# The last stage dissolved: all shared-expert groups in the routing stage, the weighted sum inside the expert stage

### What does this kernel compute?

```
x = x + scan_layer(layernorm(x))            # x: (8, 1024, 256), so 8192 tokens; untouched by the change
xt = layernorm(x).reshape(8192, 256)
scores = softmax(xt @ gate_w.T)             # 15 experts
topk_w, topk_idx = top_k(scores, 3); topk_w /= sum(topk_w) + 1e-20
for each chosen expert e (F = 256):         # h: 512 wide, x half and gate half
    yexp[e] = (gelu(h[..., F:]) * h[..., :F] * mult[e]) @ fc2_w[e].T + fc2_b[e]
y  = sum over the 3 choices of topk_w * yexp
ys = (gelu(gs) * xs * s_mult) @ s_fc2_w.T + s_fc2_b      # shared expert, FS = 512, every token
out = x + y + ys
```

### What was edited?

The shared expert runs for all 16 groups in the routing stage (64 slots, a routing group every 4 slots), so `x_mid` holds input plus shared output for every token when that stage ends. The expert stage's tiles are numbered by the group of their first row and no longer by expert, so that the choices of the first groups are all written while later tiles are still computed. The expert of each tile comes from 16 more small products at the end of the routing stage; the table that gave it before is gone. In the expert stage SyncE loads half a group at a time (two token tiles with their three choices), VectorE adds one weighted choice behind each expert tile from tile 34 on, 174 of the 192, and the other 18 behind the last tile. The last stage is gone. In the routing stage two steps (`hots`, `place`) run one slot earlier against their group, and `keep_out` moves ahead in VectorE's slot.

```diff
-        G1 = 10
-        group_of = [j * GROUPS // G1 for j in range(G1)]
-        group_of += [g for g in range(GROUPS) if g not in group_of]
-        def shared_expert(phase_sb, weights, g0, n, to, summed_up=None):
...
-            SLOTS_ALL = G1 * KS
+            SLOTS_ALL = GROUPS * KS
             FIRST, LAST = -4, SLOTS_ALL + 3
             def turn_slot(g):
-                return 5 * g // 2 - 3
+                return KS * g - 3
             def routed_at(q):
                 return [g for g in range(GROUPS) if turn_slot(g) == q]
...
                     def fc1(q):
                         j, i = q // KS, q % KS
-                        xT_j = xnT[group_of[j] % 4]
-                        pe.wait_ge(xnT_made, group_of[j] + 1)
+                        xT_j = xnT[j % 4]
+                        pe.wait_ge(xnT_made, j + 1)
...
                         for h in (1, 0):
-                            for g in routed_at(q - 7 - h):
+                            for g in routed_at(q - 6 - h):
                                 place(g, h, n_ranked)
                                 n_placed += h
                     pe.wait_ge(blocks_made, 1)
-                    pe.matmul(bank[0:COLS, 3, 0:GROUPS], same_expert, blocks_at[:, 0:GROUPS], start=True, stop=True)
-                    pe.matmul(bank[0:COLS, 3, GROUPS:GROUPS + 1], lower_expert, blocks_at[:, GROUPS:GROUPS + 1], start=True,
+                    pe.matmul(bank[0:COLS, 3, FULL:FULL + 2 * GROUPS + 1], same_expert, blocks_at[:], start=True, stop=True)
+                    pe.matmul(bank[0:COLS, 3, BASE:BASE + GROUPS], upto_expert[:], blocks_at[:, FROM:FROM + GROUPS], start=True,
+                              stop=False)
+                    pe.matmul(bank[0:COLS, 3, BASE:BASE + GROUPS], lower_expert, blocks_at[:, TO:TO + GROUPS], start=False,
+                              stop=True)
+                    pe.matmul(bank[0:COLS, 3, EXPERT:EXPERT + 1], lower_expert, ones[0:E, 0:1], start=True,
                               stop=True).then_inc(blocks_spread, 1)
                     pe.wait_ge(out_kept, GROUPS)
                     for g in range(GROUPS):
                         pe.wait_ge(tiles_hot, g + 1)
-                        pe.matmul(bank[:, 5, 0:XT], ids_placed[g], tile_hot[g], start=(g == 0), stop=(g == GROUPS - 1))\
-                          .then_inc(tile_hot_read, 1)
+                        pe.matmul(bank[:, 5, 0:XT], ids_placed[g], tile_hot[g], start=(g == 0), stop=(g == GROUPS - 1))
+                        pe.matmul(bank[0:1, 2, 0:XT], expert_at[:, g:g + 1], tile_hot[g], start=(g == 0),
+                                  stop=(g == GROUPS - 1)).then_inc(tile_hot_read, 1)
...
-                    def tile_table():
-                        table(dve.tensor_tensor(over, counted[:].unsqueeze(2).to_broadcast([P, E, TILES]),
-                                                step_f[:].unsqueeze(1).to_broadcast([P, E, TILES]), ALU.is_gt))
-                        table(dve.tensor_reduce(n_tiles[:], over, AX.X, ALU.add))
-                        table(dve.tensor_tensor_scan(tiles_to[:], ones[:, 0:E], n_tiles[:], 0.0, ALU.mult, ALU.add))
-                        table(dve.tensor_tensor(past[:], two_f[:].unsqueeze(2).to_broadcast([P, 2, E]),
-                                                tiles_to[:].unsqueeze(1).to_broadcast([P, 2, E]), ALU.is_ge))
-                        table(dve.tensor_reduce(owner[:], past[:], AX.X, ALU.add))
                     def blocks():
-                        counts_i = ints[0:E, 0:GROUPS + 1]
-                        table(dve.tensor_copy(counts_i, counts_at))
-                        table(dve.tensor_scalar(counts_i, counts_i, 7, None, ALU.logical_shift_right))
-                        dve.tensor_copy(blocks_at, counts_i).then_inc(blocks_made, 1)
+                        table(dve.tensor_copy(blocks_i[:, FULL:FULL + GROUPS], counts_at[:, 0:GROUPS]))
+                        table(dve.tensor_scalar(blocks_i[:, FROM:FROM + GROUPS + 1], counts_at, float(P - 1), None, ALU.add))
+                        table(dve.tensor_scalar(blocks_i[:], blocks_i[:], 7, None, ALU.logical_shift_right))
+                        dve.tensor_copy(blocks_at[:], blocks_i[:]).then_inc(blocks_made, 1)
                     def tiles_of_blocks():
-                        ahead_i = ints[0:COLS, 0:GROUPS]
+                        full, base = spread_out[:, FULL:FULL + GROUPS], spread_out[:, BASE:BASE + GROUPS]
+                        begun_at, begun_to = spread_out[:, FROM:FROM + GROUPS], spread_out[:, TO:TO + GROUPS]
                         dve.wait_ge(blocks_spread, 1)
-                        table(dve.tensor_copy(first_block, bank[0:COLS, 3, 0:GROUPS + 1]))
-                        table(dve.tensor_scalar(ahead_f, first_block[:, 0:GROUPS], -1.0, ring_no, ALU.mult, ALU.add))
-                        table(dve.tensor_copy(ahead_i, ahead_f))
-                        table(dve.tensor_scalar(ahead_i, ahead_i, RING_COLS - 1, None, ALU.bitwise_and))
-                        table(dve.tensor_copy(ahead_f, ahead_i))
-                        table(dve.scalar_tensor_tensor(tile_of, ahead_f, first_block[:, GROUPS:GROUPS + 1],
-                                                       first_block[:, 0:GROUPS], ALU.add, ALU.add))
+                        table(dve.tensor_copy(spread_out[:], bank[0:COLS, 3, 0:EXPERT + 1]))
+                        table(dve.tensor_scalar(ahead_f[:], full, -1.0, ring_no, ALU.mult, ALU.add))
+                        dve.tensor_tensor(begun[:], begun_to, begun_at, ALU.subtract)
+                        dve.memset(newest[:, 0:1], 0.0)
+                        table(dve.tensor_copy(ahead_i[:], ahead_f[:]))
+                        dve.tensor_scalar(has_begun[:], begun[:], 0.0, None, ALU.is_gt)
+                        dve.tensor_scalar(none_begun[:], begun[:], 0.0, None, ALU.is_equal)
+                        table(dve.tensor_scalar(ahead_i[:], ahead_i[:], RING_COLS - 1, None, ALU.bitwise_and))
+                        dve.tensor_tensor(to_newest[:], base, begun[:], ALU.add)
+                        table(dve.tensor_copy(ahead_f[:], ahead_i[:]))
+                        table(dve.scalar_tensor_tensor(to_newest[:], to_newest[:], -1.0, has_begun[:], ALU.add, ALU.mult))
+                        dve.tensor_tensor(first_at[:], base, begun_at, ALU.subtract)
+                        table(dve.tensor_tensor(block_no[:], ahead_f[:], full, ALU.add))
+                        table(dve.tensor_tensor_scan(newest[:, 1:GROUPS + 1], none_begun[:], to_newest[:], 0.0, ALU.mult, ALU.add))
+                        dve.tensor_tensor(begins[:], block_no[:], begun_at, ALU.is_ge)
+                        table(dve.tensor_tensor(tile_of[:], first_at[:], block_no[:], ALU.add))
+                        dve.tensor_tensor(has_begun[:], block_no[:], begun_to, ALU.is_lt)
+                        table(dve.tensor_tensor(tile_of[:], tile_of[:], newest[:, 0:GROUPS], ALU.subtract))
+                        dve.scalar_tensor_tensor(expert_at[:], has_begun[:], spread_out[:, EXPERT:EXPERT + 1], begins[:],
+                                                 ALU.mult, ALU.mult)
+                        table(dve.tensor_tensor(tile_of[:], tile_of[:], begins[:], ALU.mult))
+                        table(dve.tensor_tensor(tile_of[:], tile_of[:], newest[:, 0:GROUPS], ALU.add))
                         dve.wait_ge(hots_read, 2 * GROUPS)
                         for g in range(GROUPS):
...
+                        dve.tensor_copy(tile_expert[:], bank[0:1, 2, 0:XT])
...
+                        for g in routed_at(q - 8):
+                            keep_out(g)
...
-                            tile_table()
                         for g in routed_at(q - 2):
                             choose(g)
                             if g + 3 < GROUPS:
                                 measure(g + 3)
-                        if i == 3 and 0 <= j < G1:
+                        if i == 3 and 0 <= j < GROUPS:
                             add_bias(j)
-                        for g in routed_at(q - 8):
-                            keep_out(g)
                         for h in (1, 0):
-                            for g in routed_at(q - 6 - h):
+                            for g in routed_at(q - 5 - h):
                                 hots(g, h)
...
+            HALF = GT // 2
+            y3_in = [sb(f"y3_in{c}", [P, HALF, TOPK * D]) for c in range(2)]
+            total_in = [sb(f"total_in{c}", [P, HALF, D]) for c in range(2)]
+            choices_loaded, totals_loaded, added, totals_stored = (
+                sems("choices_loaded"), sems("totals_loaded"), sem("added"), sems("totals_stored"))
+            ADDS = HALF * TOPK
+            def half_rows(t, g, h):
+                return group_rows(t, g)[:, h * HALF:(h + 1) * HALF, :]
+            def tiles_upto(g):
+                return min(XT, GN * TOPK * (g + 1) // P + E - 1)
...
+                @block.sync
+                def _(sp):
```

(235 more changed lines are left out.)

32 lines of the change are left out of this document (4 added, 28 removed).

### Where does the old version spend its time?

How to read it: one execution, slowest core, us unless ns; L and a number is a source line. 1 busy time by engine, 2 the same in 40 slices (tenths; PEclk the granted TensorE clock), 3 DMA queues, 4 the chain that set the end, 5 groups by cost and what they waited for, 6 DMA issues and landing times. The chain is left out here.

```text
span 1775.4 us, 25647 instructions
## 1 busy us (share of the span) xinstructions
PE 1511.1 (85%) x6172; PEld 963.2 (54%) x6172; DVE 1156.5 (65%) x2325; ACT 863.1 (49%) x1474; POOL 998.7 (56%) x850
## 2 busy tenths in 40 slices
PE   6893767676677499999897899999999999996997
PEld 3442445444445366666666566666666666663564
DVE  5665999999999656666766344444444444442698
ACT  6887999889898332222210334334333333432210
POOL 6886887888888222322222566666666666662000
PEclk9996887988889789999999899999999999998999
DMA  4333233332332254432132322222222222235895
GB/s 142 133 120 136 73 123 126 112 114 107 119 119 96 98 176 150 150 118 104 48 126 76 112 87 87 89 86 89 87 87 89 87 88 88 87 89 188 301 352 205
DMA packets 68446, 215.81 MB, mean 122 GB/s; under 512 B 13680, under 2 KB 14704, under 8 KB 68208
## 3 DMA queue, kind: packets, MB, share of 16 engines
q1 hardware_dynamic: 41520, 132.71, 20.8%
q0 software_dynamic: 21696, 60.84, 10.4%
q10 hardware_dynamic: 5120, 20.86, 3.3%
HBM read 147.78 MB, written 66.58 MB: 121 GB/s over the span
## 5 line engine op out<-in xcount | busy, mean ns | idle before, releaser
L1858 PE MATMUL bank<-arena_dt,xgT 128*128 x832 | 393.9, 596 | 0.1
L738 POOL TENSOR_TENSOR state<-arena_x,b_all 128x1024 f32<-128x1024 f32 x128 | 301.9, 2370 | 66.2 <-issue 63.7
L762 PE MATMUL bank<-ident,state 128*128 128x128 f32 x1024 | 200.5, 330 | 152.5 <-ACT scaled L675 71.7
L1950 DVE TENSOR_TENSOR hid<-bank,arena_x 128x512 f32<-128x512 f32 x208 | 143.9, 692 | 251.7 <-PE bank L1858 251.7
L1819 POOL DMA_INDIRECT choice_out<-ye,ids x208 | 205.9, 990 | 161.6 <-DVE ye L1964 158.3
L817 DVE TENSOR_TENSOR_SCAN state<-bank,state 128x1024 f32<-128x1024 f32 x128 | 291.5, 2278 | 5.0 <-POOL state L738 4.9
L762 PEld LDWEIGHTS bank<-ident,state 128*128 128x128 f32 x1024 | 156.4, 211 | 202.9 <-DVE state L817 116.1
L1810 POOL DMA_INDIRECT xg<-x_norm,tokens x208 | 203.0, 976 | 71.8 <-issue 60.9
L1925 ACT ACTIVATE gluT<-bank 128x256 f32<-128x256 f32 x208 | 80.0, 385 | 322.0 <-PE bank L1867 320.4
L1875 PE MATMUL bank<-arena_x,gluT 128*128 x832 | 213.9, 380 | 0.0
L1858 PEld LDWEIGHTS bank<-arena_dt,xgT 128*128 128x128 f32 x832 | 142.8, 192 | 100.8 <-issue 100.8
(11 more groups left out here) (210 smaller groups left out, 2439.6 us busy)
## 6 DMA issues: line engine op xcount, KB each, us to landing
b_all<-bc_rows SPq DMA_DIRECT2D x64, 512.0 KB, 3.6
arena_x<-choice_out SPq DMA_DIRECT2D x16, 1536.0 KB, 10.2
xin<-in_x SPq DMA_DIRECT2D x16, 512.0 KB, 3.6
x_skip<-xin SPq DMA_DIRECT2D x16, 512.0 KB, 2.6
y_acc<-x_skip SPq DMA_DIRECT2D x8, 1024.0 KB, 6.8
x_mid<-y_acc SPq DMA_DIRECT2D x8, 1024.0 KB, 6.5
arena_x<-x_mid SPq DMA_DIRECT2D x16, 512.0 KB, 5.0
x_norm<-arena_x SPq DMA_DIRECT2D x16, 512.0 KB
```

The source lines that it names most:

```text
L738: pool.tensor_tensor(state[j % STATES][:, :, here], gT[:, :, b, here], b_all[j % BUFS][:, here].unsqueeze(1).to_broadcast([P, KD, TH]), AL ...
L762: last = pe.transpose(bank[:, TURN + (BY_PE * j + q) % 2, i * D + k * P:i * D + (k + 1) * P], state[j % STATES][:, k, t // GT * CH + t % G ...
L1858: last = pe.matmul(bank[:, 2 + s, :], xgT[s][:, k, :], w1[:, k, ds(e_no * (2 * F), 2 * F)], start=(k == 0), stop=(k == KD - 1))
L1950: dve.tensor_tensor(hid[s][:], bank[:, 2 + s, :], b1[:, ds(e_no * (2 * F), 2 * F)], ALU.add).then_inc(hid_made, 1)
```

### How fast was the old version?

| what | value |
|---|---|
| time, median of 3 runs | 1774.3 us (1773.29 to 1775.87) |
| profiled execution, span | 1775.4 us |
| busy PE / DVE / ACT / POOL | 1511.1 / 1156.5 / 863.1 / 998.7 us |
| mean DMA rate over the span | 122 GB/s |
| routing stage, first to last shared-expert gelu | 637.2 to 943.7 us |
| expert stage ends (last scatter issued) | 1617.5 us |
| last stage, loads issued from | 1623.1 us |

### What happened to the run time?

The kernel now needs 7.8% more time.

The kernel after takes 1914.0 us (median of 4 runs, 1909.4 to 1918.5) against 1774.8 us before (the three runs above and one more): ratio 1.0779, 95% interval 1.0751 to 1.0807. It is 7.8% slower. The profiled execution spans 1916.5 us.

What follows compares the result with a forecast made beforehand. TensorE was taken to bound the kernel in both stages. Removing the last stage (-143 us) and moving six groups (+124) gave -19; 8 more idle and 3 for the table made net -8: 1766 us, range 1746 to 1787.

Steps and rivals of the forecast that it cites:

- about 8 us more idle on the 16 wider rounds: Routing stage: TensorE's idle time before the placing products, already 14.8 us, grows by about 8 us with four slots per group.
- the bunching of VectorE's steps in one slot: Routing stage: choosing, measuring, bias and hots fall in one VectorE slot, ahead of the product that waits for them.
- strongest way to a slower kernel: Routing rounds: bunching costs 2 us more in each, 32 us instead of 8, ending near 1790 us; slower given 0.24.
- The moved work: Routing stage: six shared groups at 20.7 us each add 124 us, filling no free time since TensorE is nearly full.
- The last stage's removal: Kernel's end: the span ends 15 us after the last scatter's issue, so some 143 us go.
- The weighted sum in the expert stage: Expert stage: 192 adds, about 81 us, fit in VectorE's free half, and the stage's pace holds beside the extra loads.
- The table at the stage's end: End of the routing stage: 16 added products and a longer table, less the old table, cost 3 us.

### Why was the prediction wrong?

The prediction said 1766 us, 8 us less than before. The kernel took 1914.0, 139 us more.

**The main cause.** TensorE stood still in the routing stage, because GpSimd's work for it was stuck behind other work in GpSimd's own queue. In this stage VectorE makes 0/1 tables for each group, GpSimd multiplies row numbers into them, and TensorE's placing products use them. GpSimd's program, before and after, has the normalisation of the group four further on ahead of these multiplications, and that normalisation needs VectorE's measuring of that later group. The change makes a group's tables one slot earlier and, since a new routing group now begins every four slots and not every 2.5, the measuring one or two slots later against them. So the measuring, which came before the tables, now comes a slot behind the first of them. TensorE stood some 10 us in twelve of the sixteen rounds (the last four have no later group to normalise, and waited 0.5 us each), 126.4 us in all, where it had stood 14.8. With GpSimd's multiplications put ahead of the normalisation steps and nothing else changed, the kernel took 1776.8 us instead of 1914.0, and the wait was 12.2 us. With GpSimd's order left and VectorE's measuring issued two slots earlier it took 1768.6. In the old kernel, measuring issued two slots later cost 67.5 us (1843.3 against 1775.8) with no other change. How the loss divides between the wider rounds and the earlier tables was not measured.

**The step that failed.** The prediction put "about 8 us more idle on the 16 wider rounds". TensorE's idle time before the placing products rose by 111.6 us (126.4 less 14.8). The prediction saw the row that showed the wait (14.8 us, mostly for GpSimd behind VectorE), but took the bunching of VectorE's steps in one slot for its reason and scaled it. It never asked which instruction stands ahead of the multiplication in GpSimd's program, and in which slot VectorE frees that one. Its strongest way to a slower kernel, 2 us more of this idle time in every round, 32 us in all and an end near 1790 us, had the right place, the wrong reason, and well under a third of the 111.6 us.

**What followed from it.** The prediction had no term for TensorE's clock. The granted clock was 0.88 over the 64 slots and 1.00 with the multiplications first, and the same products were busy 442.62 us instead of 418.23. Twelve placing products took 2.88 us behind a gap and 1.47 us elsewhere. So of the 137.5 us by which the slots of the two kernels differ, 113.1 are idle time and 24.4 are slower products. The Trainium skill, in "TensorE: Matmul & The Clock Gate", section "What's actually happening", says that activity releases TensorE from the lower of its two clocks. The trace agrees: the clock was low behind the gaps and 1.00 without them, with the same products.

**The moved work** was put at 124 us for six groups, plus 8 for wider rounds, 132 in all. With the multiplications first, the 64 slots took 433.3 us against 306.5 for 40: 126.8 more. The sum is near, in part by luck: TensorE was busy 131.3 us more (418.23 against 286.98), which is 7 us above the 124, and its idle time in the slots did not rise by 8 us but fell by 4.4 (15.1 against 19.5).

**The last stage's removal** was put at 143 us. From the last scatter to the end it was 157.9 us before and 17.6 after: 140.3. Right within 3 us. The tail has two loads in series, each of which VectorE awaited (4.9 and 3.4 us), and the program issues the second load only once the store from its buffer has landed.

**The weighted sum in the expert stage** was expected to cost nothing there. The 208 tiles took 622.7 us from first to last scatter, 622.8 before. Right: TensorE was busy 100.00 of 100 us after and 200.00 of 200 before, at full clock in both.

**The table at the stage's end** was put at 3 us and cost 17.5 (45.6 us from last gelu to the end of its products, 28.1 before). The sixteen added products stand between the wide ones and stretch the row of products from 5.9 us to 28.4, 22.5 us more, at half clock; the steps ahead of the row took 5.0 us less (17.2 against 22.2). With the multiplications first, leaving out fifteen of the sixteen took the kernel from 1776.8 to 1759.9 us. This term explains why, even without the queue's loss, the change gains nothing: -140.3 + 126.8 + 17.5 is +4.0, and the kernel with the multiplications first measured 0.9993 of the kernel before. Why the row ran at half clock stays open.

The repeated gap has a reading in the Trainium skill, "Perfetto Trace Analysis", section "Optimization Strategy": the same bubble over and over can mean too few buffers. The runs do not bear this reading out here: no buffer was added, and a change of order alone took 114 of 126 us away. It was the order in one queue.

### What carries over to other kernels?

When steps are moved against each other in a software pipeline, list for every engine the program order of one round and, for each instruction that another engine waits for, what stands ahead of it in its queue and in which slot that is freed. Here GpSimd was idle for 31.7 us, the last 6.3 of them with its work ready, because an instruction whose result was not needed for two more rounds stood first. A small wait in the profile (14.8 us here) is not a cost to be scaled by the size of the change; its releaser must be followed back once more, to what released that.

### What did the runs show of the hardware that was not expected?

- In the row of table products, TensorE stayed at half clock for 28.4 us although the profile shows it busy 28.41 of 28.5 us. It had stood 3.9 us just before. The row alternated products of 128 columns of weights with products of one column. In the kernel with the measuring issued earlier the clock rose in the same row after 8.9 us.
- A product with one column of weights and 208 moving columns is not small in time: with its wide partner (128 columns of weights) it takes 0.99 us at full clock, where the wide one in a row of its own took 0.37.
- Nearly twice the DMA traffic in the expert stage (167 against 88 GB/s) and 174 more VectorE additions there left TensorE's pace as it was: 622.7 us for 208 tiles against 622.8.
